# A decoder layer on one core: constant matmuls ahead of x1's transposes, batch 1 projected over three banks, the base weight turned in two parts, new orders at both ends

**Profiler page.** One profiled execution on the slowest core, in us unless ns is written; L12 is line 12 of the kernel. 1 busy time (PEld: TensorE's weight loads), 2 busy tenths in 40 slices (PEclk: granted clock), 3 DMA queues, 4 the chain that ended last, 5 costly groups with the idle time before them and its releaser, 6 DMA issues.

```text
span 938.3 us, 22588 instructions
## 1 busy us (share of the span) xinstructions
PE 807.2 (86%) x10182; PEld 523.8 (56%) x10227; DVE 517.6 (55%) x1061; ACT 323.9 (35%) x422; POOL 86.0 (9%) x103
## 2 busy tenths in 40 slices
...
DMA packets 18878, 27.06 MB, mean 29 GB/s; under 512 B 5464, under 2 KB 7640, under 8 KB 18784
## 3 DMA queue, kind: packets, MB, share of 16 engines
...
## 4 chain that ended last, share of the span: by engine, by line
PE 61%; DVE 19%; ACT 14%; issue 4%; POOL 1%; DMA 1%; ACTq 0%; POOLq 0%; SPq 0%; DVEq 0%
ACT p_b L740 8%; DVE max_b L1446 7%; PE ps L1107 7%; PE ps L1143 6%; PE ps L1028 5%; PE ps L1184 5%; PE ps L1011 4%; PE ps L1072 3%; PE ps L1048 3%; PE ps L935 3%; PE ps L862 2%; PE ps L1116 2%; PE ps L945 2%; PE ps L1036 2%; PE ps L948 2%
## 5 line engine op out<-in xcount | busy, mean ns | idle before, releaser
L740 ACT ACTIVATE p_b<-ps 128x2048 f32<-128x2048 f32 x64 | 106.5, 1664 | 116.9 <-PE ps L1116 116.9
L1446 DVE TENSOR_REDUCE max_b<-ps 128x4 f32<-128x768 f32 (+2 forms) x160 | 106.5, 710 | 43.4 <-PE ps L1084 23.7
L1107 PE MATMUL ps<-q_b,k_b 32*128 32x512 f32 (+1 forms) x512 | 66.2, 586 | 14.1 <-ACT p_b L740 8.0
L1072 PE MATMUL ps<-k_b,q_b 32*128 32x192 f32 (+2 forms) x1024 | 55.7, 332 | 24.3 <-DVE max_b L1446 22.1
L1472 DVE STREAM_TRANSPOSE o_nat<-ps 128x512 f32<-128x512 f32 x32 | 21.0, 695 | 84.9 <-PE ps L1132 84.9
L1011 PE MATMUL ps<-c_t,wq 128*128 128x256 f32 x256 | 60.7, 385 | 3.6 <-DVE out_a L1369 2.7
L1132 PE MATMUL ps<-p_b,v_b 128*32 128x256 f32 (+1 forms) x1024 | 61.7, 358 | 2.1 <-ACT p_b L740 2.0
L1326 DVE SCALAR_TENSOR_TENSOR nat<-ps,st_a,qkv_bias 128x512 f32<-128x512 f32 x48 | 35.3, 739 | 50.7 <-PE ps L862 50.5
L1072 PEld LDWEIGHTS ps<-k_b,q_b 32*128 32x128 f32 x1024 | 39.2, 184 | 41.8 <-DVE max_b L1446 35.5
L1184 PE MATMUL ps<-base_t,x_t 128*128 128x512 f32 x128 | 61.7, 608 | 0.1
L1028 PE MATMUL ps<-x_t,wq 128*128 128x256 f32 x256 | 59.9, 384 | 0.0
...
## 6 DMA issues: line engine op xcount, KB each, us to landing
...
```

The lines of the kernel that those rows point to most:

```text
L740: act.activation(p_b[:, j % 2, :, 0:cols], ps[:, 4:8, 0:cols], ACT.Exp, scale=DB ** -0.5).then_inc(pb_here.sem, 1)
L1072: pe.matmul(bank(4 + r)[:, (i % 2) * N:(i % 2) * N + 2 * n * S], q_b[strip[r], i, :, :].rearrange("p h q -> p (h q)"), k_b[strip[r], half, ...
L1107: pe.matmul(bank(4 + r)[:, 0:nb * P], k_b[strip[r], half, 2 * j:2 * j + 2, :, :].rearrange("p c s k -> p (c s k)"), q_b[strip[r], 2 * j:2 ...
L1446: ins = dve.tensor_reduce(max_b[:, half, 0, i:i + k, 2 * n:2 * n + 2], ps[:, 4 + 2 * n:6 + 2 * n, :].rearrange("p r (i n) -> p i r n", i=2 ...
```

**Old kernel.**

| | before |
|---|---|
| median of 3 runs | 942.38 us (940.92 to 942.7) |
| profiled execution, its time | 940.1 us |
| its span in the profile | 938.3 us |
| TensorE (PE) busy | 807.2 us, 86% |
| VectorE (DVE) busy | 517.6 us, 55% |
| ScalarE (ACT) busy | 323.9 us, 35% |
| mean granted TensorE clock | 0.976 of full speed |
| chain that ended last, by engine | PE 61%, DVE 19%, ACT 14%, issue 4% |

**Computes.**

```python
x = layernorm(x + attn(x, qkv_w, qkv_b, proj_w, proj_b, norm_w))      # x1
x = layernorm(x + xattn(x, ctx, Wq, Wk, Wv, Wsk, Wsv, Wo))            # x2
x = layernorm(x + ffn(x, base_w, base_b, router_w, router_b, lora_A, lora_B))
# attn:  bitlinear projections (rounded rows times sign(w)); each token's 16 heads of 32 attend
#        to each other, plus q @ kv_state, whose state comes from the chunk of 128 tokens before;
#        rmsnorm, bitlinear projection
# xattn: 32 query heads on 8 key heads of 16, keys of the context and of x, windows of 64 tokens, ALiBi
# ffn:   x @ base_w.T + base_b + 2 * (top-2 of 8 gated LoRA experts)
```

**Change tried.** The eight constant matmuls are put in front of the first transpose of x1 for batches 1 to 6. Batch 1's projections go to banks 0, 2 and 3 in turn, as batch 0's do. The base weight is turned in two parts of 16 transposes, 8 to a bank (banks 6 and 7), each with a copy behind it; before, all 32 went to four banks with one copy. The lists `first` and `last` of the engines are put in new orders; the repeated lists are as they were. In the load queue the context of batch 0, which waits for the mixed weights, goes ahead of the input of batch 1.

```diff
         def nat_bank(b, w):
-            return (0, 2, 3)[w] if isinstance(b, int) and b == 0 else 0
+            return (0, 2, 3)[w] if b < 2 else 0
...
-            first = [(0, late), (1, a0), (0, b1), (1, mix), (2, a0)]
+            first = [(0, late), (0, b1), (1, a0), (2, a0), (1, mix)]
...
-            def base_keep(b):
+            def base_keep(b, part):
...
-                act.wait_ge(turned.sem, 5)
-                act.activation(rl[:, :, 0:E], ps[:, 5, 0:KT * E].rearrange("p (k e) -> p k e", e=E), ACT.Copy).then_inc(kept.sem, 1)
-                act.wait_ge(turned.sem, 6)
-                act.activation(base_t[:, :, :], ps[:, 4:8, :], ACT.Copy).then_inc(kept.sem, 1)
+                act.wait_ge(turned.sem, 5 + part)
+                if part == 0:
+                    act.activation(rl[:, :, 0:E], ps[:, 4, 0:KT * E].rearrange("p (k e) -> p k e", e=E), ACT.Copy).then_inc(kept.sem, 1)
+                act.activation(base_t[:, 2 * part:2 * part + 2, :], ps[:, 6:8, :], ACT.Copy).then_inc(kept.sem, 1)
...
-            def base_turn(b):
+            def base_turn(b, part):
...
-                pe.wait_ge(base_in.sem, 32)
-                for k in range(KT):
-                    for j in range(4):
-                        mm = pe.transpose(bank(4 + k)[:, j * P:(j + 1) * P], raw_base[j // 2][:, j % 2, k * P:(k + 1) * P], eye)
-                mm.then_inc(turned.sem, 1)
-                pe.wait_ge(kept.sem, 5)
+                    pe.wait_ge(base_in.sem, 32)
+                else:
+                    pe.wait_ge(kept.sem, 5)
+                for k in (2 * part, 2 * part + 1):
+                    for j in range(4):
+                        mm = pe.transpose(bank(6 + k % 2)[:, j * P:(j + 1) * P], raw_base[j // 2][:, j % 2, k * P:(k + 1) * P], eye)
+                mm.then_inc(turned.sem, 1)
...
                         if n >= 3:
                             keep_on(b, 0, 3)
                             nat_here(pe, b, n - 2)
+                    elif b == 1:
+                        if n == 0:
+                            xq_here(pe, b)
+                        elif n == 1:
+                            outa_here(pe, 0)
+                        elif n >= 3:
+                            nat_here(pe, b, n - 2)
...
                     if isinstance(b, int) and b == NB - 1:
                         qc_here(pe, b)
                         keep_on(b, NB - 1, 16)
+                    elif b:
+                        for _ in range(8):
+                            pe.matmul(bank(6), eyeb, bc("sel"), start=True, stop=True)
                 x1_here(pe, b, t + 1)
```

More of the change, by code:

```diff
@@ L575, in c2 @@
                 pool.tensor_tensor(rs_c[:, 1, :], rs_c[:, 0, :], neghalf, ALU.pow).then_inc(rc_here.sem, 1)
-            first = [(0, a0), (0, a1), (0, a3), (1, a0), (1, a1), (0, a4)]
-            last = [(4, b4), (6, a3), (7, a0), (6, a4), (4, c1), (7, a1), (4, c2), (5, b4), (7, a3), (5, c1), (7, a4), (5, c2), (6, b4), (6, c1),
+            first = [(0, a0), (0, a1), (0, a3), (1, a0), (0, a4), (1, a1)]
+            last = [(4, b4), (6, a3), (7, a0), (7, a1), (6, a4), (4, c1), (4, c2), (5, b4), (7, a3), (5, c1), (7, a4), (5, c2), (6, b4), (6, c1),
                     (6, c2), (7, b4), (7, c1), (7, c2)]
@@ L756, in _ @@
             of = lambda f, *n: lambda b: f(b, *n)
[L757 to L772, removed]
@@ new lines, in _ @@
+            first = [(0, a1), (-1, early), (0, late), (0, a1_q), (0, a1_state), (0, a1_v), (0, of(a2_m, 0)), (0, of(a2_x, 0)), (0, b1_mix),
+                     (0, of(base_keep, 0)), (0, of(a3_sq, 0)), (0, of(a2_m, 1)), (0, of(a2_x, 1)), (0, of(base_keep, 1)), (0, of(b1_c, 0)),
+                     (0, of(b1_c, 1)), (0, of(a3_sq, 1)), (0, of(b1_qc, 0)), (0, b1_kc), (0, a3_t), (1, a1), (0, of(a4, 0)), (0, of(b1_k, 0)),
+                     (0, of(b1_x1, 0)), (0, of(a4, 1)), (0, of(b1_qc, 1)), (1, a1_q), (0, of(b1_x1, 1)), (1, a1_state), (1, a1_v), (0, of(b1_k, 1)),
+                     (1, of(a2_m, 0)), (1, of(a2_x, 0)), (0, b1_v), (1, of(b1_c, 0)), (1, of(a3_sq, 0)), (1, of(b1_c, 1)), (1, of(a2_m, 1)),
+                     (1, of(a2_x, 1)), (1, of(a3_sq, 1)), (0, of(b2, 0)), (1, of(b1_qc, 0)), (1, b1_kc), (1, a3_t), (2, a1), (0, of(b2, 1)),
+                     (0, of(b3, 0)), (0, of(b3, 1)), (0, of(b3, 2))]
@@ new lines, in _ @@
+            last = [(5, of(b3, 3)), (5, of(b3, 4)), (5, of(b3, 5)), (5, of(b3, 6)), (5, of(b3, 7)), (6, of(b1_k, 0)), (6, of(b1_qc, 1)), (4, c2_y),
+                    (7, a1_q), (7, a1_state), (7, a1_v), (5, of(b4_x2, 0)), (5, of(b4_x2, 1)), (6, of(a4, 0)), (6, of(a4, 1)), (7, of(a2_m, 0)),
+                    (6, of(b1_x1, 0)), (6, of(b1_x1, 1)), (7, of(a2_x, 0)), (7, of(a3_sq, 0)), (6, b1_v), (6, of(b1_k, 1)), (7, of(b1_c, 0)),
+                    (7, of(a2_m, 1)), (7, of(b1_c, 1)), (7, of(a2_x, 1)), (7, of(a3_sq, 1)), (6, of(b2, 0)), (5, of(c1_x2, 0)), (5, of(c1_x2, 1)),
+                    (5, c1), (7, of(b1_qc, 0)), (7, b1_kc), (6, of(b2, 1)), (7, a3_t), (6, of(b3, 0)), (5, c2), (6, of(b3, 1)), (6, of(b3, 2)),
+                    (6, of(b3, 3)), (6, of(b3, 4)), (6, of(b3, 5)), (6, of(b3, 6)), (6, of(b3, 7)), (5, c2_y), (7, of(b1_qc, 1)), (6, of(b4_x2, 0)),
+                    (6, of(b4_x2, 1)), (7, of(a4, 0)), (7, of(a4, 1)), (7, of(b1_x1, 0)), (7, of(b1_x1, 1)), (6, of(c1_x2, 0)), (7, of(b1_k, 0)),
+                    (6, of(c1_x2, 1)), (7, of(b1_k, 1)), (6, c1), (7, b1_v), (6, c2), (7, of(b2, 0)), (7, of(b2, 1)), (7, of(b3, 0)), (7, of(b3, 1)),
+                    (7, of(b3, 2)), (7, of(b3, 3)), (7, of(b3, 4)), (7, of(b3, 5)), (7, of(b3, 6)), (7, of(b3, 7)), (6, c2_y), (7, of(b4_x2, 0)),
+                    (7, of(b4_x2, 1)), (7, of(c1_x2, 0)), (7, of(c1_x2, 1)), (7, c1), (7, c2), (7, c2_y)]
@@ L815, in proj_total @@
                 pe.matmul(bank(4)[:, 0:2], ones, abs_sums[:, 4:6], start=True, stop=True).then_inc(total.sem, 1)
-            def base_turn(b):
+            def base_turn(b, part):
                 if not (isinstance(b, int) and b == 0):
                     return
-                pe.wait_ge(pkept.sem, 1)
-                pe.wait_ge(scaled.sem, 4)
-                pe.wait_ge(rout_in.sem, 16)
-                for k in range(KT):
-                    mm = pe.transpose(bank(5)[:, k * E:(k + 1) * E], router_nat[0:E, k * P:(k + 1) * P], eye[0:E, 0:E])
-                mm.then_inc(turned.sem, 1)
-                pe.wait_ge(kept.sem, 4)
-                pe.wait_ge(base_in.sem, 32)
-                for k in range(KT):
-                    for j in range(4):
-                        mm = pe.transpose(bank(4 + k)[:, j * P:(j + 1) * P], raw_base[j // 2][:, j % 2, k * P:(k + 1) * P], eye)
-                mm.then_inc(turned.sem, 1)
-                pe.wait_ge(kept.sem, 5)
+                if part == 0:
+                    pe.wait_ge(pkept.sem, 1)
+                    pe.wait_ge(scaled.sem, 4)
+                    pe.wait_ge(rout_in.sem, 16)
+                    for k in range(KT):
+                        pe.transpose(bank(4)[:, k * E:(k + 1) * E], router_nat[0:E, k * P:(k + 1) * P], eye[0:E, 0:E])
+                    pe.wait_ge(base_in.sem, 32)
[4 more added lines that the diff above has]
+                        mm = pe.transpose(bank(6 + k % 2)[:, j * P:(j + 1) * P], raw_base[j // 2][:, j % 2, k * P:(k + 1) * P], eye)
+                mm.then_inc(turned.sem, 1)
             def keep_on(b, alone, n):
@@ L989, in b1_c @@
                         pe.wait_ge(pkept.sem, 1)
-                        pe.wait_ge(kept.sem, 5)
+                        pe.wait_ge(kept.sem, 6)
                     c_here(pe, b)
@@ L1197, in _ @@
[L1197 to L1208, removed]
@@ L1209, in _ @@
-            last = [(7, of(a1_qkv, 1, [0])), (5, of(b3_s, 3)), (5, of(b3_w, 2)), (5, of(b3_s, 4)), (5, of(b3_w, 3)), (4, of(c2, 1, 1)),
-                    (5, of(b3_s, 5)), (5, of(b3_w, 4)), (4, of(c2_lora, 1)), (7, of(a1_qkv, 1, [1])), (5, of(b3_s, 6)), (7, of(a1_qkv, 1, [2])),
-                    (5, of(b3_w, 5)), (5, of(b3_s, 7)), (5, of(b3_w, 6)), (5, of(b3_w, 7)), (6, of(b1_qc, 1, range(2))), (7, a1_qt),
-                    (6, of(b1_qc, 1, range(2, KT))), (5, of(b4, 0, 0)), (7, a1_state), (5, of(b4, 1, 0)), (7, of(a1_v, 0)), (5, of(b4, 0, 1)),
-                    (5, of(b4, 1, 1)), (7, of(a1_v, 1)), (7, of(a2_s, 0, range(HT))), (6, of(b1_x1, 0)), (7, of(a2_m, 0)), (6, of(b1_x1, 1)),
-                    (7, of(a2_x, 0, range(HT))), (6, of(b1_v, range(2))), (6, of(b1_v, range(2, KB))), (7, of(a2_v, 0)), (6, b1_k),
-                    (6, of(b1_q, 0, range(2))), (7, of(a2_s, 1, range(HT))), (6, of(b1_q, 1, range(2))), (6, of(b1_q, 0, range(2, KT))),
-                    (7, of(b1_c, 0)), (6, of(b1_q, 1, range(2, KT))), (7, of(a2_m, 1)), (7, of(b1_c, 1)), (7, of(a2_x, 1, range(HT))),
+                     (0, of(a1_qkv, 1, [1])), (0, of(a1_qkv, 1, [2])), (0, a1_qt), (0, a1_state), (0, late), (0, of(a1_v, 0)), (0, of(a1_v, 1)),
@@ new lines, in _ @@
```

(83 more changed lines are left out.)

29 lines of the change are left out of this document (10 added, 19 removed).

**Forecast.** TensorE, busy for 86% of the span, was taken as the bound. The sum was written as 942.4 - 18 (constants) - 5 (first steps) + 2 (stall) - 1 (last steps) = 918 us, between 908 and 931 us 8 times in 10.

**Outcome.** New time over old: 0.9756, so faster.

The new kernel took 919.52 us (median of 4 runs, 917.29 to 920.41) against 942.06 us (940.92 to 942.7) for the kernel before on the same chip: a ratio of 0.9756, 95% interval 0.9737 to 0.9776. It is 22.5 us faster.

What follows compares the result with a forecast made beforehand.

Steps and rivals of the forecast that it cites:

- The mechanism of the constants: Ahead of x1's transposes, batches 1 to 6: eight constant matmuls take about 2.0 us, end before x1 comes, add nothing.
- One remark: Batch 0, which already runs constants at its waits, keeps the clock; no size given.
- 3.0 us for each of six batches, 18 us: Behind the wait for x1, batches 1 to 6: constants save 3.0 us each; batch 2's windows gave 3.4 us lost.
- some 5 us in all: First steps: the 1.97 us wait for the base weight copy goes, and batch 1's projections lose eviction waits like one of 0.85 us.
- 2 us for a stall: New input order may stall VectorE, batch 1's input loading behind a transfer that waits for mixed weights; 2 us given back.
- The last steps were given 1 us: End of the kernel: the same work in another order, taken to save 1 us.

**Why the prediction was right, and which of its terms were off.**

The main cause is the granted clock of TensorE, at two places; at the second of them it goes together with waits. First, ahead of x1's transposes TensorE stood idle for about 2.7 us in each of batches 1 to 6, and the clock then fell from 2.4 to 1.2 GHz (0.50 in the windows) for several us. Eight constant matmuls in that wait keep it at 1.00. With the constants alone the old kernel went from 940.9 to 931.5 us; the new kernel without them took 929.0 us in place of 919.5. Second, batch 1's projections over three banks run in one block of 7.0 us; with one bank in the same orders TensorE waited 0.85 us ahead of five of the six groups, the clock stood at 0.50 for about 14 us, and the kernel took 927.8 us, 8.8 us more than the kernel with three banks that differs from it otherwise only in the old last steps (919.0 us). Five waits are 4.3 us; the rest is about what the clock accounts for (an estimate: with three banks some 3.4 us of that stretch are at the lower clock, and 14 - 3.4 us at half speed cost at most 5.3 us). In the old orders, where other steps stand between the projections, the three banks alone took off only 3.6 us, so this gain hangs on the new order too. These two places make 9.4 + 8.8 = 18.2 of 22 us. Some 3.7 us remain (940.9 - 927.8 - 9.4) for the base weight turned in two parts and the new orders at the start; no run parts these two.

**The mechanism of the constants held.** The prediction said that the wait for x1 lowers the clock, that nothing but TensorE sets the pace right behind it, and that eight constants end before x1 comes. The traces bear this out: the clock is 1.00 behind every x1 where the constants stand, they end 0.75 to 1.1 us before it, and the lead over the old kernel grows by 10.8 us between batch 1 and batch 7. With the constants taken out it does not grow (-0.2 us). That TensorE alone sets the pace there holds nearly: with sixteen constants x1's transposes of batch 2 began 0.54 us later by that batch's own delay and a fixed later step 0.27 us later, so the time at which ScalarE writes the second half of x1 takes up a part of the delay. One remark does not hold throughout: batch 0, which has constants in its waits, was said to keep the clock. Windows of the kernel before, behind the wait of 1.97 us for the copy of the turned base weight, which has no constants:

```profile
46.00:49.00 3.00, 2.32 (x48) 2.09 (x50) 0.00 (x0) 0.50 (x2) 0.00 (x0) 0.67 0.00 0
49.00:52.00 3.00, 2.89 (x45) 1.62 (x48) 0.00 (x0) 3.00 (x4) 0.00 (x0) 0.77 0.00 0
```

In the new kernel's profile the clock falls to 0.57 there too, with ten constants shortly before.

**Its size was off: "3.0 us for each of six batches, 18 us".** It measured 1.8 us a batch in the traces (10.8 / 6) and 9.4 to 10 us in the timed runs. The term was drawn from one batch, and from the worse kind. Windows of the kernel before behind x1 of the batch after it, batch 3:

```profile
414.00:417.00 3.00, 1.48 (x8) 1.40 (x9) 1.97 (x6) 2.33 (x5) 0.00 (x0) 0.77 0.00 0
417.00:420.00 3.00, 3.00 (x67) 2.43 (x69) 0.00 (x0) 1.18 (x3) 0.00 (x0) 0.66 0.00 0
420.00:423.00 3.00, 3.00 (x120) 3.00 (x112) 0.00 (x0) 1.72 (x1) 0.00 (x0) 1.00 0.03 5
```

That is (0.23 + 0.34) x 3 / 0.50 = 3.4 us at the lower clock, half of the 6.8 us that the same sum gives for batch 2 (0.64, 0.50 and 0.73 in its windows), behind the same wait of 2.69 us. The batches alternate: windows of 20 us give a clock of 0.91 for batches 1, 3 and 5, and 0.83, or as much in two windows (0.95 and 0.88), for 2, 4 and 6. And the whole half-speed stretch was taken as TensorE at work. TensorE's timeline of the kernel before, from x1's transposes to a fixed later step of its list (the one on `p_a`), in batch 2 and in batch 3:

```profile
310.55 1.09 PE L983 MATMUL ps<-cf,x 128*128 128x128 f32 x4 [2.69 <-ACT x L675]
...
319.41 0.39 PE L945 MATMUL ps<-p_a,nat 128*32 128x128 f32 x8
...
415.52 0.99 PE L983 MATMUL ps<-cf,x 128*128 128x128 f32 x4 [2.69 <-ACT x L675]
...
423.13 0.40 PE L945 MATMUL ps<-p_a,nat 128*32 128x128 f32 x8
```

The same two steps in the new kernel, batch 2 and batch 3:

```profile
300.75 0.66 PE L994 MATMUL ps<-cf,x 128*128 128x128 f32 x4 [1.03 <-ACT x L675]
...
307.01 0.40 PE L953 MATMUL ps<-p_a,nat 128*32 128x128 f32 x8
...
403.09 0.66 PE L994 MATMUL ps<-cf,x 128*128 128x128 f32 x4 [0.75 <-ACT x L675]
...
409.46 0.40 PE L953 MATMUL ps<-p_a,nat 128*32 128x128 f32 x8
```

Before, the way takes 8.86 us in batch 2 and 7.61 us in batch 3; in the new kernel it takes 307.01 - 300.75 = 6.26 us in batch 2 and 6.37 us in batch 3. So 2.6 and 1.2 us were there to be had, where half of the stretches at the lower clock says 3.4 and 1.7 us: part of each stretch lay in the idle time before x1.

**The first steps were undervalued: "some 5 us in all", less 2 us for a stall.** They gave 8.6 us in the profiled pair and about 12.5 us by the runs (8.8 for the banks, 3.7 for the rest). The waits for the evictions were counted, the lower clock that stood over the same stretch before was not: 0.83 for the 20 us from 80 us on is 6.8 us at half speed, 3.4 us of time at most, and with three banks 3.4 us of such a stretch remained in the new kernel's profile. So the clock explains a part of what was missed and the stall that was given back another 2 us; for the rest no run shows which of the new steps it came from. The feared stall of VectorE cost nothing that the trace shows. VectorE's timeline of the new kernel where it needs batch 1's input:

```profile
60.12 1.22 DVE L1268 TENSOR_REDUCE st_a<-x_in 128x2 f32<-128x1024 f32 x1 [2.44 <-DMA x_in<-x]
...
64.27 0.72 DVE L1375 STREAM_TRANSPOSE sum_a<-ps 128x512 f32<-128x512 f32 x1 [2.40 <-PE ps L956]
```

It does wait 2.44 us for the load, but afterwards it waits 2.40 us more for TensorE: the step was moved into time that VectorE had to spare.

**The last steps were given 1 us and bring none that can be measured:** with the old lists there the kernel took 919.0 us.

**The sum had a slip.** 942.4 - 18 - 5 + 2 - 1 is 920.4 us, not the 918 us that was written. That the total came out near 919.5 us was luck: two errors cancelled, the constants put 8 us too high and the first steps about 9 us too low (a net 3 us against some 12).
